# Loads ahead of their stage, a split on two engines, and an offset added in a tail, in a four-layer graph and mixture kernel

**Trace summary.** How to read it: one execution, slowest core, us unless ns; L and a number is a source line. 1 busy time by engine, 2 the same in 40 slices (tenths; PEclk the granted TensorE clock), 3 DMA queues, 4 the chain that set the end, 5 groups by cost and what they waited for, 6 DMA issues and landing times. The chain is left out here.

```text
span 2030.3 us, 38825 instructions
## 1 busy us (share of the span) xinstructions
PE 1775.8 (87%) x13118; PEld 1665.3 (82%) x13118; DVE 1420.1 (70%) x2654; ACT 1093.0 (54%) x1814; POOL 583.8 (29%) x364
## 2 busy tenths in 40 slices
PE   6898697999993749699999999999996778599997
PEld 4696597999993636699999988999994578599997
DVE  5564666788886475899999986555553399565664
ACT  2332333698891314577677755666663243356664
POOL 0110211355440000233242302444420045134552
PEclk9898897899996879899999998999997899699999
DMA  1220224477621310100000023444212121334432
GB/s 56 82 75 19 72 86 134 129 226 251 184 34 42 121 69 0 50 30 17 27 28 15 15 74 135 149 150 130 46 21 52 34 72 57 135 97 127 129 78 47
DMA packets 54234, 167.25 MB, mean 82 GB/s; under 512 B 7264, under 2 KB 34272, under 8 KB 46528
## 3 DMA queue, kind: packets, MB, share of 16 engines
q1 hardware_dynamic: 30128, 134.94, 19.1%
q0 software_dynamic: 18240, 24.92, 7.2%
q10 hardware_dynamic: 5776, 6.24, 0.9%
HBM read 144.18 MB, written 23.28 MB: 82 GB/s over the span
## 5 line engine op out<-in xcount | busy, mean ns | idle before, releaser
L1648 PE MATMUL mix_pup<-mix_rows_t,mix_up 128*128 128x128 f32 x4432 | 514.0, 276 | 2.8 <-ACT mix_rows_t L1709 2.8
L1648 PEld LDWEIGHTS mix_pup<-mix_rows_t,mix_up 128*128 128x128 f32 x4432 | 506.3, 193 | 4.2 <-ACT mix_rows_t L1709 4.2
L1961 DVE TENSOR_TENSOR mix_down<-mix_w_down,mix_down 128x2048 fp32r<-128x2048 f32 (+1 forms) x95 | 202.4, 2130 | 160.9 <-ACT mix_down L1744 159.5
L2034 POOL DMA_INDIRECT slot_out<-mix_y,mix_ids x95 | 155.4, 1636 | 400.0 <-ACT mix_y L1718 272.4
L2025 POOL DMA_INDIRECT mix_rows<-slot_rows,mix_ids x95 | 209.6, 2206 | 177.7 <-DMA slot_rows<-mix_xn 75.3
L77 PE MATMUL mix_pout<-mix_down,mix_h_t 128*128 128x256 f32 x702 | 206.2, 294 | 2.7 <-ACT mix_y L1718 1.5
L79 PE MATMUL mix_pout<-mix_down,mix_h_t 128*128 128x256 f32 x702 | 198.3, 282 | 0.0
L78 PE MATMUL mix_pout<-mix_down,mix_h_t 128*128 128x256 f32 x702 | 198.2, 282 | 0.0
L1075 ACT CAST heads_att_t<-heads_turned 128x512 fp32r<-128x512 f32 (+1 forms) x352 | 132.2, 462 | 107.8 <-PE heads_turned L1023 107.8
L1565 ACT COPY mix_up<-mix_w_up 128x1800 f32 (+2 forms) x95 | 160.5, 1689 | 35.1 <-issue 34.3
L1744 ACT CAST mix_down<-mix_w_down 128x2048 fp32r (+1 forms) x95 | 167.5, 1763 | 12.2 <-PE mix_pout L79 12.2
(11 more groups left out here) (343 smaller groups left out, 3848.3 us busy)
## 6 DMA issues: line engine op xcount, KB each, us to landing
mix_w_down<-in_w_down SPq DMA_DIRECT2D x24, 1024.0 KB
mix_w_up<-in_w_up SPq DMA_DIRECT2D x16, 1028.0 KB, 5.1
mix_w_up<-in_w_up SPq DMA_DIRECT2D x8, 2048.0 KB, 7.9
att_adj<-in_adj_rows SPq DMA_DIRECT2D x22, 704.0 KB, 4.0
mix_w_up<-in_w_up SPq DMA_DIRECT2D x8, 1536.0 KB, 6.3
spread_adj<-in_adj_t SPq DMA_DIRECT2D x11, 704.0 KB, 4.1
heads_mask<-in_adj_rows SPq DMA_DIRECT2D x11, 704.0 KB, 4.0
gat_adj<-in_adj_t SPq DMA_DIRECT2D x11, 704.0 KB, 4.2
```

The source lines that it names most:

```text
L1648: ins = pe.matmul(pup[b][k][:, (m - m0) * P:(m - m0 + 1) * P], up[u][:, w:w + P], rows_t[u][:, c, :], start=(c == 0), stop=(c == DC - 1))
L1961: dve.tensor_tensor(low[:, :].unsqueeze(1), weights.down[:, bass.ds(own_side, 1), 0:KH * D], high[:, :].bitcast(F32).unsqueeze(1), ALU.sub ...
L2034: pool.indirect_dma_start(out=acc[:, :], out_offset=bass.IndirectOffsetOnAxis(ap=ids[:, j:j + 1], axis=0), in_=y[u][:, :], in_offset=None, ...
```

**Starting point.**

| what | before |
|---|---|
| time, median of 3 runs | 2036.11 us (2034.4 to 2036.34) |
| the profiled execution: its time, its span | 2032.23 us, 2030.3 us |
| TensorE busy with matmuls | 1775.8 us (87% of the span) |
| VectorE busy | 1420.1 us (70%) |
| ScalarE busy | 1093.0 us (54%) |
| GpSimd busy | 583.8 us (29%) |
| mean granted TensorE clock | 0.928 of full speed |

**Task.**

```python
x = x + _L0_gnn_ref(_layernorm(x), adj, ...)     # two attention layers: q, k, v of each, softmax + adj
x = x + _L0_ffn_ref(_layernorm(x)[None], ...)    # 16 experts, top 2; result normalised, * gamma + beta
x = x + _L1_gnn_ref(_layernorm(x), adj, ...)     # adj @ (x @ W) + b
x = x + _L1_ffn_ref(_layernorm(x)[None])
x = x + _L2_gnn_ref(_layernorm(x), adj, ...)     # 8 heads of 64, masked by adj
x = x + _L2_ffn_ref(_layernorm(x)[None], ...)    # 8 experts, top 2
x = x + _L3_gnn_ref(_layernorm(x), adj, adj, ...)
x = x + _L3_ffn_ref(_layernorm(x)[None], ...)    # 8 experts, top 2
```

**Modification.**

- `start` loads `x` in three pieces, computes the row statistics of `proj0` as they arrive, and issues the loads of `proj0`'s weights; the first attention issues the loads of `proj1`'s weights behind its last adjacency tile.
- `proj2` issues the loads of `spread`'s bias and its first two adjacency tiles and splits the first of them (the high part on ScalarE behind its second tile, the low part on VectorE behind its third).
- A projection's rounding copy of its column weights moves from ScalarE's start to behind its second tile.
- `heads` makes the high parts of its first tile on ScalarE and the low parts on VectorE; GpSimd begins the second tile's split once the first is done.
- In `mix0` the addition of `beta` to all of `x` moves from GpSimd, after the rows are normalised, to VectorE, after the last slot's result.
- Each mixture begins with a square root of one column on ScalarE, and the square root of its variances stands behind 1 or 4 tiles instead of 2 or 8.

```diff
 def start_stage(nc, g, d, held):
-            sp.dma_start(g.x[:, :, :], d["x"]).then_inc(loaded, 16)
-            sp.wait_ge(loaded, 32)
+            for b, (k0, k1) in enumerate(GROUPS):
+                sp.dma_start(g.x[:, k0:k1, :], d["x"][:, k0:k1, :]).then_inc(x_in[b], 16)
+            held.load(sp)
+            sp.wait_ge(loaded, 16)
...
+            for b, (k0, k1) in enumerate(GROUPS):
+                dve.wait_ge(x_in[b], 16)
+                for i in range(k0, k1):
+                    dve.bn_stats(g.stats[:, i, :], g.x[:, i, :]).then_inc(made, 1)
 def project_stage(..., held=None, ahead=None, first_tiles=None):
+            if ahead is not None:
+                ahead(sp)
...
+                if first_tiles is not None and isinstance(i, int) and i == 2:
+                    dve.wait_ge(first_tiles.high_ready, 1)
+                    first_tiles.split_low(dve, 0)
...
-            if wc is not None:
-                act.wait_ge(w_in, 16 * n_loads)
-                act.copy(wcs[0][:, :, :], wc[:, :, :]).then_inc(wc_high, 1)
...
+                if wc is not None and isinstance(t[0], int) and t[0] == 1:
+                    act.wait_ge(w_in, 16 * n_loads)
+                    act.copy(wcs[0][:, :, :], wc[:, :, :]).then_inc(wc_high, 1)
+                if first_tiles is not None and isinstance(t[0], int) and t[0] == 1:
+                    act.wait_ge(first_tiles.adj_in[0], 16)
+                    first_tiles.split_high(act, 0)
 def attention_stage(..., held=None):
             tiles(sp, NT, body)
+            if held is not None:
+                held.load(sp)
 def heads_stage(...):
-                if not (isinstance(i, int) and i < 2):
+                if isinstance(i, int) and i == 1:
+                    pool.wait_ge(qs_ready[0], 1)
+                else:
                     pool.wait_ge(scores_ready, HEADS * (i - 1))
-                    pool.sem_inc(split_begun, 1)
+                pool.sem_inc(split_begun, 1)
...
+            for e in range(2):
+                for to in (e, 1 - e):
+                    own, into = slice(e * HD, (e + 1) * HD), slice(to * HD, (to + 1) * HD)
+                    act.copy(qs[0][into, 0, :, e, :], qt[own, :, 0:P]).then_inc(first_high, 1)
...
             for e in range(2):
                 for to in range(2):
                     own, into = slice(e * HD, (e + 1) * HD), slice(to * HD, (to + 1) * HD)
-                    dve.tensor_copy(qs[0][into, 0, :, e, :], qt[own, :, 0:P]).then_inc(first_split, 1)
-            dve.wait_ge(first_split, 4)
-            for e in range(2):
-                for to in range(2):
-                    own, into = slice(e * HD, (e + 1) * HD), slice(to * HD, (to + 1) * HD)
+                    dve.wait_ge(first_high, 2 * e + 1)
                     dve.tensor_tensor(qs[0][into, 1, :, e, :], qt[own, :, 0:P], qs[0][own, 0, :, e, :].bitcast(F32),
                                       ALU.subtract).then_inc(first_split, 1)
 def mixture(...):
+            act.activation(spare[:, :], g.ones[:, 0:1], ACT.Sqrt)
             for a in range(NT):
-                if a == (2 if known else 8):
+                if a == (1 if known else 4):
                     act.wait_ge(root_asked, 1)
...
+            if n == 0:
+                dve.wait_ge(params_in, 32)
+                dve.wait_ge(rows_ready, NT)
+                dve.tensor_tensor(g.x[:, :, :], g.x[:, :, :], each(offset[:, :], NT), ALU.add).then_inc(offset_added, 1)
             for b, (k0, k1) in enumerate(BACK):
                 dve.wait_ge(reloaded[b], 16)
...
-            if n == 0:
-                pool.wait_ge(params_in, 32)
-                pool.wait_ge(rows_ready, NT)
-                pool.wait_ge(turn_ready, NT)
-                pool.tensor_tensor(g.x[:, :, :], g.x[:, :, :], each(offset[:, :], NT), ALU.add).then_inc(offset_added, 1)
```

More of the change, by code:

```diff
@@ L119, in load_down, with __init__, sb, load @@
               .then_inc(self.down_in, 16)
+class Held:
+    def __init__(self, nc, part, name, d_w, d_bias=None, d_cols=None):
+        def sb(what, shape):
+            return part.enter_context(nc.sbuf_tensor(f"{name}_{what}", shape, F32))
+        self.d_w, self.d_bias, self.d_cols = d_w, d_bias, d_cols
+        self.w = sb("w", [P, DC, d_w.shape[2]])
+        self.bias = sb("bias", [P, d_w.shape[2]]) if d_bias is not None else None
+        self.wc = sb("wc", [P, DC, d_cols[0].shape[2]]) if d_cols else None
+        self.bc = sb("bc", [P, d_cols[1].shape[1]]) if d_cols and d_cols[1] is not None else None
+        self.w_in = nc.alloc_semaphore(f"{name}_w_in")
+        self.loads = 1 + (self.bias is not None) + (self.wc is not None) + (self.bc is not None)
+    def load(self, sp):
+        sp.dma_start(self.w[:, :, :], self.d_w).then_inc(self.w_in, 16)
+        if self.bias is not None:
+            sp.dma_start(self.bias[:, :], self.d_bias.to_broadcast(list(self.bias.shape))).then_inc(self.w_in, 16)
+        if self.wc is not None:
+            sp.dma_start(self.wc[:, :, :], self.d_cols[0]).then_inc(self.w_in, 16)
+        if self.bc is not None:
+            sp.dma_start(self.bc[:, :], self.d_cols[1]).then_inc(self.w_in, 16)
+class AdjTiles:
+    def __init__(self, nc, part, name):
+        def sb(what, dt=F32):
+            return part.enter_context(nc.sbuf_tensor(f"{name}_{what}", [P, NT, P], dt))
+        self.adj = [sb(f"adj{u}") for u in range(2)]
+        self.parts = [[sb(f"parts{u}{part_}", F32R) for part_ in range(2)] for u in range(2)]
+        self.adj_in = [nc.alloc_semaphore(f"{name}_adj_in{u}") for u in range(2)]
+        self.high_ready = nc.alloc_semaphore(f"{name}_high_ready")
+        self.low_ready = [nc.alloc_semaphore(f"{name}_low_ready{u}") for u in range(2)]
+    def load(self, sp, d, i, u):
+        sp.dma_start(self.adj[u][:, :, :], d["adj_t"][bass.ds(i, 1), :, :, :].rearrange("a p k n -> (a p) k n")) \
+          .then_inc(self.adj_in[u], 16)
+    def split_high(self, act, u):
+        act.copy(self.parts[u][0][:, :, :], self.adj[u][:, :, :]).then_inc(self.high_ready, 1)
+    def split_low(self, dve, u):
+        high, low = self.parts[u]
+        dve.tensor_tensor(low[:, :, :], self.adj[u][:, :, :], high[:, :, :].bitcast(F32), ALU.subtract) \
+           .then_inc(self.low_ready[u], 1)
 class Stage:
@@ L153, in block, with start_stage @@
         return self.ctx.enter_context(self.nc.Block())
-def start_stage(nc, g, d):
+def start_stage(nc, g, d, held):
     with Stage(nc, "start") as st:
@@ L164, in start_stage @@
         loaded, made, filled, gates_in, summed = (st.sem(x) for x in ("loaded", "made", "filled", "gates_in", "summed"))
+        x_in = [st.sem(f"x_in{b}") for b in range(len(GROUPS))]
         block = st.block()
@@ L219, in _ @@
                                          raw[n][:, :, :], ALU.mult, ALU.add).then_inc(made, 1)
-            dve.wait_ge(made, 9)
+            for b, (k0, k1) in enumerate(GROUPS):
+                dve.wait_ge(x_in[b], 16)
+                for i in range(k0, k1):
+                    dve.bn_stats(g.stats[:, i, :], g.x[:, i, :]).then_inc(made, 1)
+            dve.wait_ge(made, 9 + NT)
 def inverse_root(dve, rstd, variance, root, asked, ready, step):
@@ L253, in project_stage @@
 def project_stage(nc, g, name, src, normalise, d_w, width, dest, d_bias=None, xn=None, xt=None,
-                  d_extra=None, extra=None, d_cols=None, cols=(), known=False):
+                  d_extra=None, extra=None, d_cols=None, cols=(), known=False, held=None, ahead=None, first_tiles=None):
     with Stage(nc, name) as st:
-        w = st.sb("w", [P, DC, width])
-        bias = st.sb("bias", [P, width]) if d_bias is not None else None
+        if held is not None:
+            d_cols, d_bias = held.d_cols, held.d_bias
+        w = held.w if held is not None else st.sb("w", [P, DC, width])
+        bias = None if d_bias is None else held.bias if held is not None else st.sb("bias", [P, width])
         wx = st.sb("wx", [P, DC, extra.shape[2]]) if extra is not None else None
-        wc = st.sb("wc", [P, DC, d_cols[0].shape[2]]) if d_cols else None
+        wc = None if not d_cols else held.wc if held is not None else st.sb("wc", [P, DC, d_cols[0].shape[2]])
         wcs = [st.sb(f"wcs{part}", wc.shape, F32R) for part in range(2)] if d_cols else None
-        bc = st.sb("bc", [P, d_cols[1].shape[1]]) if d_cols and d_cols[1] is not None else None
+        bc = None if not d_cols or d_cols[1] is None else held.bc if held is not None else \
+            st.sb("bc", [P, d_cols[1].shape[1]])
         stats = g.stats if known else st.sb("stats", [P, NT, 6])
@@ L276, in project_stage @@
         ring = [st.banks(f"ring{u}", 1) for u in range(4)]
-        w_in = st.sem("w_in")
+        w_in = held.w_in if held is not None else st.sem("w_in")
         stats_done, root_asked, root_ready, rstd_step = (
@@ L285, in project_stage @@
         ring_free = [st.sem(f"ring_free{n}") for n in range(4)]
-        n_loads = 1 + (d_bias is not None) + (extra is not None) + (
```

(81 more changed lines are left out.)

**After the run.** Faster: a run takes 1.2% less time than it did.

The changed kernel takes 2010.3 us (median of 4 runs, 2007.41 to 2012.09) where the kernel before took 2035.74 us on the same chip; the ratio is 0.9882, with a 95% interval of 0.9869 to 0.9894. The two profiled executions differ by 20.0 us in their spans (2030.3 and 2010.3).

What follows compares the result with a forecast made beforehand. No engine was taken as the limit where the change acts, but waits at barrier-closed stage starts and one VectorE sort step. 5.8 + 6 + 7.5 + 2 + 3 - 0.8 = 23.5 us gave 2012.5 us, range 2006 to 2020.

Steps and rivals of the forecast that it cites:

- The sort: First mixture's sort: with GpSimd's addition gone, a VectorE subtraction falls from 6.01 us to its neighbours' 0.2 us; 5.8 us go.
- The addition in the tail: First mixture's tail: the addition returns on VectorE at about 3 us, inside 8.95 us of idle time, and costs nothing.
- The second projection's weights: Second projection's start: its first work waited 6.61 us, nearly all for its own weights; about 6 us go.
- The spread stage: Spread's first product: about 9.5 of 11.49 us idle go, less some 2 for the split in the projection's loop; 7.5.
- The start: Kernel's beginning: 3.69 us of statistics move under the input's load, whose end still holds them back; 2 us gained.
- Heads: Heads' first product: halved copies and subtractions would give 5.5 us; output weights, mask and GpSimd's split leave 3.
- The early square roots: Mixtures: the early square roots cost perhaps 0.8 us in all.
- The strongest case against: TensorE, with fewer pauses, gets a clock two hundredths below 0.928: some 39 us lost, about 2051 us; slower overall: chance 0.02.

**Why the prediction was right.**

The main cause is that three waits on the path are gone, each closed in by a barrier or a chain: the wait for the second projection's weights, the wait for the spread stage's first tiles and their split, and one VectorE step that stood still while GpSimd added `beta`. Each was undone alone: with the second weights loaded in their own stage again the stretch grew by 7.3 us, with the spread's loads and split back in theirs by 8.7 us, and with the addition back on GpSimd by 5.0 us. That is 21.0 us, each part good to about 1 us, where the medians differ by 25.4 us and the two profiled spans by 20.0; the other parts (2.2 at the start, 1.0 in heads, up to some 4 lost in the last two mixtures) nearly cancel in the profiled pair.

The forecast sum of 23.5 us came within 2 us of the 25.4 by some luck as well: it was too high in the tail and in heads and too low in the sort, the spread stage and the second projection. Point by point, with the forecast of each term:

- The sort was to lose 5.8 us. The step fell from 6.01 to 0.17 us, just so. With the addition in the sort the first mixture took 298.40 us to its read back, with it behind the last scatter 291.63, so the sort gave 6.8 us in all, one more than the step. Nearly all of that one stood where VectorE waited 1.05 us for TensorE's products of the sort, a wait of at most 0.32 us where the addition was out of the way.
- The addition in the tail was to cost nothing, since it fitted into VectorE's idle 8.95 us. That step failed: it cost 1.8 us. The 3.08 us addition ran beside GpSimd's issue of the last scatter, which took 3.78 in place of 1.55 us, and the read back that everything waits for started later. With the addition held back until that scatter had landed, the issue took 1.55 us, the first mixture's stretch fell from 293.39 to 291.63 us, and only then did the addition cost nothing. Idle time of one engine was taken for free time, and the blocking that the forecast had just counted in the sort was not looked for in the other direction. The Trainium skill, "SBUF — State Buffer", section "SBUF: two separate sides", says that a VectorE operation with two on-chip inputs and a GpSimd operation that reads on-chip memory exclude each other, each for the whole instruction; the sort's pair, 6.01 beside 6.14 us, agrees. The tail's pair, 3.78 beside 3.08 us, behaves the same way, but whether a scatter's issue counts as such a read no run here shows.
- The second projection's weights were to bring about 6 us; the stretch became 6.3 us shorter, and 7.3 us longer when they were put back alone.
- The spread stage was to bring 9.5 less 2 for the split inside the projection's loop, 7.5 in all. Up to the stage's first product 8.1 us came (56.45 to 48.37 us from the first mixture's read back): the wait fell by 9.6 us and the way there grew by 1.5. From that product to the shift stage the profiled pair shows 1.0 us more (47.40 to 46.41 us, granted TensorE clock 0.97 and 1.00 of the 2.4 GHz level). The forecast had no such term, and it is not shown to be the change's: the same code took 46.41 to 47.69 us there in five traces, granted 1.00 in three and 0.96 in two.
- The start was to bring 2 us and brought 2.2, or 1.0 to 2.6 by the spread of seven traces; it was not undone alone.
- Heads was to bring 3 us and brought 1.0 over the stage in the profiled pair, 1.0 to 2.3 by seven traces; from its first load to VectorE's first reduction it went from 11.58 to 9.84 us. The mechanism was right and the size off. The split on two engines took 3.49 us in place of 8.55, so 5.1 went there, near the 5.5 that the forecast began from. Then the first product still waits (9.93 us of idle time in all) for the output weights, by a wait that the program sets ahead of it although it does not read them, VectorE then 3.31 us for the mask behind them in the queue, and GpSimd's split for the second tile runs beside the mask's steps (1.18 us for a step that took 0.29).
- The early square roots were to cost 0.8 us. With the roots put back alone the first mixture took 0.6 to 0.8 us less, so the cost is shown there. In the profiled pair the last two mixtures became 4.1 us longer; how much of that is the roots' stays open, since the same code spreads by 3.6 us in the second mixture alone.
- The projections' moved rounding copy had no term and was not undone. The shift stage and fourth projection, where it would be seen, took 89.58 us before and 88.19 to 90.28 us after: nothing can be told from that.
- The strongest case against, a lower clock for lack of pauses, did not come: the mean granted clock was 0.928 before and 0.931 after.

**What to carry to other kernels.**

Where a barrier closes every stage, look at each stage's first row with its idle time: a load issued one stage earlier can save nearly the whole wait (here 6.61 us became 0.96). When work is moved into idle time, ask not only whether its engine is idle, but what the other engines issue in that time, and keep VectorE's large operations on two operands clear of GpSimd's work that is on the path. When parts of a change are worth 2 to 8 us in 2000, read stretches of the trace, and of several traces: whole times are too coarse.

**What had not been expected of the hardware.**

A VectorE addition on data in on-chip memory holds up the issue of an indirect DMA on GpSimd: 3.78 us beside a 3.08 us addition, 1.55 us in both runs that moved the addition away from it. The trace of before had it already, amid the slots of the first mixture:

```profile
440.26 2.29 DVE L1961 TENSOR_TENSOR mix_down<-mix_w_down,mix_down 128x2048 fp32r<-128x2048 f32 x1 [0.54 <-ACT mix_down L1744]
440.65 3.37 POOL L2034 DMA_INDIRECT slot_out<-mix_y,mix_ids  x1 [3.90 <-DMA slot_out<-mix_y,mix_ids]
```

In the eight traces 31 scatter issues began at least 0.04 us after the start of such a subtraction or of the 3.08 us addition and before its end, and all 31 ended 1.43 to 1.47 us after it ended. So the issue seems to stand still until VectorE has finished, and then to take nearly its usual 1.55 us. The Trainium skill, "DMA: Bandwidth & Descriptors", section "SWDGE vs HWDGE vs iDMA", names such a conflict between VectorE and the descriptors that GpSimd writes, for VectorE's two-port modes alone; the rows here show the hold behind operations on two tensors, and do not tell the mode.

One and the same code took up to 6.3 us more or less in different executions. From the first mixture's read back to the end nothing differs between the changed kernel and the runs with the addition back on GpSimd and with the second weights back (with the run whose addition waits for the last scatter, the late addition, it is 7.8 us; that one differs only in work that ends before its data return). The windows of those four, one each (changed kernel, addition back, second weights back, late addition):

```profile
613.86:2010.30 1396.44, 1223.08 (x9143) 1152.04 (x9143) 986.64 (x1840) 760.85 (x1254) 416.71 (x228) 0.92 0.23 71
```

```profile
617.81:2017.50 1399.69, 1226.38 (x9143) 1154.41 (x9143) 986.88 (x1840) 760.74 (x1254) 416.42 (x228) 0.92 0.24 70
```

```profile
622.49:2015.90 1393.41, 1219.74 (x9143) 1148.26 (x9143) 986.31 (x1840) 759.92 (x1254) 416.34 (x228) 0.93 0.24 71
```

```profile
614.20:2006.10 1391.90, 1217.24 (x9143) 1146.40 (x9143) 989.19 (x1841) 759.90 (x1254) 415.01 (x228) 0.93 0.24 71
```

The counts of instructions are alike, but for the late addition's own; TensorE's busy time (the number behind the length) goes with the length, and the granted clock (third from the end) is 0.92 in the two longer and 0.93 in the two shorter. That the granted clock makes this spread is likely by these numbers, but no run changed the clock alone. Why all four runs with the addition back on GpSimd lay at 2019 us and above, 6 us over what its stretch explains, stays open.
